# FFN opening of a vision transformer block: two row loads moved ahead of the weight load, destinations of the second wave moved behind the first split, gelu's table loaded by a small early activation

## What was changed

It has five parts. SyncE issues the loads of tiles 0 and 1 as soon as the first tile list exists and the first wave's sends have landed, ahead of the loads of the second layer's weights. VectorE's `destinations(1, ...)` and `tally(1)` no longer stand ahead of tile 0: parts 0 to 2 follow the first split, parts 3 and 4 and the tally lie in the slots of tile 0. ScalarE runs a small gelu activation ahead of the first tile, and turns its order of `norm_x(1)` and `high_x(0)` round. TensorE waits for the second wave's destinations at layer 2 of tile 1, not of tile 0. `UNIT_TILE` goes from 2 to 3, which moves the units and what follows from them (`HOT_TILE`, `SEND_TILE`, the second of `LIST_TILES`) by one tile.

```diff
--- before.py
+++ after.py
@@ -79,7 +79,8 @@
 WF = 2 * W1F + W2F
 SEND_FIRST = 8
 
-UNIT_TILE = 2
+UNIT_TILE = 3
+LOADS_AHEAD = 2
 UNITS = (WAVES[2] + 1) // 2
 HOT_TILE = UNIT_TILE + (UNITS + 1) // 2
 SEND_TILE = HOT_TILE + 4
@@ -888,6 +889,10 @@
                 wait(sp, z_done, i - 3)
                 sp.dma_start(xt[:, s, :, :].rearrange("p j c -> p (j c)"), x_rows(sp, i)).then_inc(x_in[s], 16)
 
+            sp.wait_ge(ready[0], 1)
+            sp.wait_ge(sent_rows[0], 16 * WAVES[0])
+            for i in range(LOADS_AHEAD):
+                load(i, i % 4)
             sp.wait_ge(wg_low, 1)
             sp.wait_ge(g_consts, 3)
             sp.wait_ge(pad_ready, 3)
@@ -895,9 +900,7 @@
             sp.wait_ge(g_logit, sum(GROUPS))
             for h in range(2):
                 sp.dma_start(w2s[:, h, :], wsplit[:, h * WF + 2 * W1F:(h + 1) * WF]).then_inc(w2_in, 16)
-            sp.wait_ge(ready[0], 1)
-            sp.wait_ge(sent_rows[0], 16 * WAVES[0])
-            for i in range(READY_TILES[0]):
+            for i in range(LOADS_AHEAD, READY_TILES[0]):
                 load(i, i % 4)
             sp.wait_ge(ready[1], 1)
             sp.wait_ge(sent_first, 16 * SEND_FIRST)
@@ -1129,9 +1132,6 @@
             for part in range(E + 1):
                 choose(1, part)
             scales(2)
-            for part in range(5):
-                destinations(1, part)
-            tally(1)
 
 
             def split_x(i, s):
@@ -1188,6 +1188,10 @@
 
             def last_wave(i, slot):
 
+                if i == 0 and slot < 2:
+                    destinations(1, 3 + slot)
+                if i == 0 and slot == 2:
+                    tally(1)
                 k = 3 * (i - HOT_TILE) + slot
                 if k == 0:
                     dve.wait_ge(u_logit, UNITS)
@@ -1228,6 +1232,8 @@
                     last_wave(i, 2)
 
             split_x(0, 0)
+            for part in range(3):
+                destinations(1, part)
             tile_loop(dve, tile, ready)
             output(NT - 1, (NT - 1) % 4, (NT - 1) % 2)
 
@@ -1324,9 +1330,10 @@
                     if counted and b == 3:
                         norm_unit(u + 2)
 
+            act.activation(padt[:, 0:1], bg2[:, 0:1], ACT.Gelu)
             norm_x(0, 0, 0, 1)
+            high_x(0, 0)
             norm_x(1, 1, 1, 1)
-            high_x(0, 0)
             tile_loop(act, tile, ready)
 
         @block.tensor
@@ -1403,6 +1410,7 @@
                 if b == 0:
                     if isinstance(i, int) and i == 0:
                         pe.wait_ge(w2_in, 32)
+                    if isinstance(i, int) and i == 1:
                         pe.wait_ge(dest_done[1], 1)
                     wait(pe, o_done, i - 1)
                 if b % 2 == 0:
```

## The computation

```python
def _L0_ffn_ref(x, Wg, bg, W1, b1, W2, b2):
    gate_logits = jnp.einsum('bte,en->btn', x, Wg) + bg
    top = jnp.argmax(gate_logits, axis=-1)
    h = jax.nn.gelu(jnp.einsum('bte,neh->nbth', x, W1) + b1[:, None, None, :], approximate=False)
    y = jnp.einsum('nbth,nhe->nbte', h, W2) + b2[:, None, None, :]
    onehot = jax.nn.one_hot(top, N_EXP, dtype=x.dtype)
    out = jnp.einsum('nbte,btn->bte', y, onehot)
    return out
...
h = _L0_tok_ref(x, L0_tok_W_proj, L0_tok_b_proj)
h = jnp.concatenate([jnp.broadcast_to(cls_tok, (h.shape[0], 1, h.shape[2])), h], axis=1)
h = h + _L0_attn_ref(_layernorm(h, axis=-1), ...)
h = h + _L0_ffn_ref(_layernorm(h, axis=-1), ...)
```

## Where the time went without the edit

| what | value |
|---|---|
| median time of three runs | 1458.04 us |
| the profiled execution | 1457.11 us, its span 1455.1 us |
| PE, DVE, ACT, POOL busy over the span | 91%, 80%, 58%, 42% |
| granted TensorE clock, 720 to 730 / 730 to 735 / 735 to 900 us | 0.50 / 0.77 / 1.00 |
| the first wave's last send begins | 709.96 us |
| sends: one row DMA, median from issue to landing (page, part 6) | 2.4 us |
| w2s loads issued (two) | 713.75 us |
| DMA share and rate, 715 to 720 us | 0.92, 378 GB/s |
| VectorE ends the third wave's scales / the second's destinations begin | 719.74 / 719.77 us |
| gelu's table load before the first gelu | 728.36 us, takes 1.28 us |
| ScalarE normalises a tile at | 855.35, 863.14, 870.93 us |
| GpSimd's stores of successive tiles begin at | 840.45, 848.52, 856.47, 864.54 us |
| PE busy, 750 to 900 us | 150.0 of 150 us |

### One profiled run, no edit

The page is one execution under the profiler, slowest core; times in us unless marked ns, Lnnn a source line. Parts: engine busy times, 40 slices in busy tenths (PEclk is TensorE's granted clock), DMA queues, the critical chain, the costliest instruction groups (busy, mean ns, idle before and its releaser), DMA issues. The chain is left out here.

```text
span 1455.1 us, 45668 instructions
## 1 busy us (share of the span) xinstructions
PE 1329.0 (91%) x14582; PEld 1267.8 (87%) x14582; DVE 1157.1 (80%) x2517; ACT 842.8 (58%) x1589; POOL 607.0 (42%) x659
## 2 busy tenths in 40 slices
PE   6999999999996999445499999999999999999996
PEld 5989999999996999335499999899998999999995
DVE  4788676766766888799889998998887888888884
ACT  3667555555553444256477776566665666666662
POOL 1122111211212666137477772377776333333333
PEclk9999999999998999655599999999999999999998
DMA  9755744555441555302323321233333221221120
GB/s 306 261 183 196 303 152 152 206 210 189 151 152 46 146 161 159 126 9 81 135 93 104 105 95 57 62 104 109 106 110 98 62 62 58 60 62 59 58 62 17
DMA packets 79359, 177.09 MB, mean 122 GB/s; under 512 B 11564, under 2 KB 60190, under 8 KB 78574
## 3 DMA queue, kind: packets, MB, share of 16 engines
q1 hardware_dynamic: 54786, 123.78, 25.8%
q0 software_dynamic: 19648, 40.12, 8.0%
q10 hardware_dynamic: 4780, 11.20, 2.3%
HBM read 129.46 MB, written 46.28 MB: 121 GB/s over the span
## 5 line engine op out<-in xcount | busy, mean ns | idle before, releaser
L1398 PE MATMUL cps<-H,w1s 128*128 128x256 f16 x3060 | 435.5, 274 | 2.5 <-DVE H L1141 2.5
L1414 PE MATMUL cps<-w2s,H 128*128 x3672 | 402.5, 246 | 4.2 <-DVE H L1141 4.2
L1289 ACT ACTIVATE H<-cps,b1s 128x256 f32<-128x256 f32 x612 | 288.1, 471 | 201.0 <-PE cps L1398 186.4
L1509 POOL DMA_INDIRECT out<-H x204 | 218.1, 1069 | 293.2 <-issue 292.5
L1414 PEld LDWEIGHTS cps<-w2s,H 128*128 128x128 f16 x3672 | 321.0, 98 | 19.9 <-issue 5.9
L1398 PEld LDWEIGHTS cps<-H,w1s 128*128 x3060 | 290.1, 98 | 26.5 <-issue 3.1
L314 PE MATMUL acc<-wp,xh 128*128 128x193 f16 x1176 | 291.6, 248 | 7.7 <-DVE xl L432 3.8
L316 PE MATMUL acc<-wp,xh 128*128 128x193 f16 x1176 | 292.1, 248 | 0.0
L317 PE MATMUL acc<-wp,xl 128*128 128x193 f16 x1176 | 291.4, 248 | 0.0
L432 DVE TENSOR_TENSOR xl<-tp,xh 128x896 f16<-128x896 f32 x168 | 183.0, 1089 | 119.1 <-ACT xh L228 118.7
L228 ACT ACTIVATE xh<-tp 128x896 f16<-128x896 f32 x168 | 154.0, 916 | 183.4 <-PE tp L297 178.7
(11 more groups left out here) (193 smaller groups left out, 1873.4 us busy)
## 6 DMA issues: line engine op xcount, KB each, us to landing
xr<-x SPq DMA_DIRECT2D x84, 896.0 KB, 4.5
H<-rows SPq DMA_DIRECT2D x102, 196.0 KB
skew<-kpad SPq DMA_DIRECT2D x48, 394.0 KB, 3.4
wsplit<-H ACTq DMA_DIRECT2D x1, 5376.0 KB, 15.1
out<-H POOLq DMA_INDIRECT x204
rows<-H,dest POOLq DMA_INDIRECT x197, 2.4
w1s<-wsplit SPq DMA_DIRECT2D x2, 1536.0 KB, 9.6
H<-w ACTq DMA_DIRECT2D x1, 2304.0 KB, 40.4
```

The costliest lines, as they stand in the source:

```text
L1289: act.activation(gel[:, b, :], ps[:, b % 3, 0:TS], ACT.Gelu, bias=b1s[:, bass.ds(NB * ex + b, 1)], scale=1 / WSCALE).then_inc(gel_done, 1)
L1398: mm = pe.matmul(o, w1s[:, h, bass.ds(ex * HID + part * W1F + b * P, P)], mov, start=(n == 0), stop=(n == 4))
L1414: mm = pe.matmul(o, g[:, s, b, t], w2s[:, h, bass.ds(ex * (NB * D) + b * D, D)], start=(b == 0 and j == 0 and n == 0), stop=(b == NB - 1 a ...
L1509: pool.indirect_dma_start(out=out_rows, out_offset=bass.IndirectOffsetOnAxis(ap=zi[:, slot, j:j + 1], axis=0), in_=z[:, slot, j, 0:D], in_ ...
```

## Expected

TensorE bounds the kernel from 727 us, a load chain its opening, GpSimd's sends tile 20; -6 us at the opening, +6 to +7.5 by tile 20, about +1 us in all: 1459.2 us, range 1455.6 to 1463.0.

## On the chip

The kernel needs nearly the same time, 0.34% more.

The changed kernel takes 1461.16 us, the median of 14 runs (1458.92 to 1465.52), against 1456.68 us for the kernel before, timed beside it (median of 14, 1454.37 to 1459.12). The ratio is 1.0034 with a 95% interval of 1.0027 to 1.0041: slower by about 4.5 us. The prediction gave 1459.2 us with a range of 1455.6 to 1463.0, which holds the time; it gave 0.68 to "within 0.2%" and 0.22 to the case that came.

A forecast was written before the change was run, and what follows sets the result against it.

The forecast's parts named there:

- within 0.2%: Whole kernel: time stays within 0.2% of the kernel before; chance 0.68.
- the case that came: Whole kernel: slower than before by over 0.2%; chance 0.22.
- about +1 us: Whole kernel: -6 at the opening, +6 to +7.5 by tile 20, the rest TensorE-bound as before.
- The opening gains 6 us: Opening: with tile 0's load ahead of the second layer's weights, layer 1 starts near 721 instead of 726.98, 6 us gained.
- The gelu table's load was mostly hidden: Opening, ScalarE: the gelu table's 1.28 us mostly hid before the change.
- The destinations end near 730.5 in place of 724.57 and GpSimd starts 6 us late: Second wave: tile 0's split, first gelu splits and residual go ahead of the destinations, so GpSimd's sends start 6 us later.
- GpSimd is saturated up to tile 20, ends 3.6 us later, and eats the gain there: Second wave's sends to tile 20: 2.4 us wait regained, tile 20 normalised 1.5 us later, TensorE 4 to 6 us ahead waits.
- ScalarE waits for the second wave's first eight sends before the units may begin: Tile 2: ScalarE's wait for the first eight sends loses some of the opening's lead; no separate size given.
- The rest is TensorE-bound as before: Behind tile 20: TensorE bounds the kernel as before, with nothing added to the sum.
- The strongest case for the other side: Destinations done by 726, GpSimd's rounds closer to 7.7 us, most of the 6 us stays: 1453.5 us; faster by over 0.2%: 0.1.

## Looking back

### Why the prediction was right in its time and wrong in where the time went

The kernel became slower by a ratio of 1.0034 (1.0027 to 1.0041), from 1456.68 to 1461.16 us. **The main cause is the unit shift: `UNIT_TILE` 3 in place of 2 moves the start of the third wave's sends by one tile, its last send comes 4.2 us later, and tile 56, which needs it, holds up the whole pipe.** That constant alone, put into the kernel before, made it 1460.69 us against 1456.88 (ratio 1.0025, 1.0016 to 1.0035). Starting the third wave's sends at tile 26 again in the changed kernel, with nothing else altered, brought 1457.3 us (ratio 0.9999, 0.999 to 1.0007). That the 6 us gained at the opening do not offset the loss has a second cause, which the prediction had: the second wave's destinations end 5.6 us later, so its sends do too, and tile 20 waits for them.

The prediction said 1459.2 us, "about +1 us" on the kernel before; its direction and range held. Its likeliest case, no change beyond 0.2%, did not come, and the rise was 4.5 us. That the time lies in the range is luck: the sum had no term for tile 56, where nearly the whole of the loss arose, and what it did have came to +0.4 us by tile 20. It was also set on the first three runs of the kernel before, 1458.04 us, where the median of 14 is 1456.68.

Times below are levelled by ScalarE's last instruction ahead of the changed part, since the untouched stages took 2.55 us more in the profiled execution after the change. The "units" are the pieces in which the third wave's gate logits are computed inside the tiles.

1. *The opening gains 6 us.* Right. Layer 1 started at 721.4 in place of 727.0 us. The reason given, that tile 0's load queues behind the second layer's weights, was only half: VectorE's destinations and tally ended at the same moment as that chain. With the early loads and the early gelu table, but the destinations left in front of the split, the high half was ready by 718.4 us in its trace and layer 1 still began level with the kernel before (kernel 1455.76 us, ratio 0.999, 0.998 to 1.0). Before, the high half was ready at 725.09 us and VectorE reached the split at 725.40. Two chains of equal length both have to be cut.

2. *The gelu table's load was mostly hidden.* Nothing speaks against it: all that the early loads and the early table brought together later on was 0.4 to 0.6 us. The load took 1.28 us in both traces, now beside the selection work of VectorE. The Trainium skill (ScalarE: Activation LUTs, What ACT_TABLE_LOAD costs) gives about 1283 ns for it, which this trace confirms; it adds a drain of about 1380 ns, and here the load began 0.02 us after the square root ended (716.44 to 716.46) and the next activation 0.01 us after the load, so no such gap was seen.

3. *The destinations end near 730.5 in place of 724.57 and GpSimd starts 6 us late.* Right: 730.2, and 5.7 us late.

4. *GpSimd is saturated up to tile 20, ends 3.6 us later, and eats the gain there.* Right in mechanism, a little smaller in size: the last send of the second wave came 2.8 us later, and tile 20 was normalised 0.4 us later than before, where the prediction had 1.5. The tiles had arrived there 3.4 us ahead, where it had 4 to 6. With all destinations in one piece behind the first split, GpSimd started 0.9 us late in place of 5.7 and the tiles kept 4.2 us of lead up to tile 55. That order lets VectorE begin the first gelu split 1.9 us later than in the changed kernel (726.3 in place of 724.4) and was worth 4.5 us of lead behind tile 20.

5. *ScalarE waits for the second wave's first eight sends before the units may begin.* Right: 2.44 us. With the units begun at tile 2 again in the changed kernel it waited 10.62 us, all tiles from number 3 on were over 4 us late, and the kernel took 1462.09 us (ratio 1.0038). The unit shift was needed for the late destinations, and cost its own time at tile 56.

6. *"The rest is TensorE-bound as before."* This step failed: it put everything behind tile 20 at nothing. The prediction looked at the second wave's boundary and not at the third's, where ScalarE already waited 3.94 us before the change. The numbers of that boundary: from the third wave's first send to its last GpSimd has hardly any room (133 sends and stores one behind the other in 178.85 us before, 1.34 us each), and the sends begin behind the store of a fixed tile. One tile later means a start 7.14 us later; two fewer stores fall into the stretch, 2 x 1.34 = 2.7 us; the shorter stretch, 175.91 us, gives 178.85 - 175.91 = 2.94 back, and 7.14 - 2.94 = 4.20 us are left, which is the shift of the last send. The wait for tile 56's rows grew from 3.94 to 7.70 us.

7. *What the stall adds.* The tiles were 0.30 us late before tile 56, 4.06 at it, and 5.73 from tile 59 on. The last 1.7 us came while the clock was low: TensorE stood idle for 5.73 us, and the granted clock was 0.50 in the first 5 us of work after it and 0.95 in the next 5, where before an idle of 1.96 us left it at 1.00. The size differs from trace to trace: with the unit shift alone an idle of 5.43 us was followed by 0.65 and 1.00, and only 0.7 us were lost behind tile 56. This is in line with the Trainium skill (TensorE: Matmul & The Clock Gate, HAM oscillation), which tells of an array that waits for a DMA long enough to be throttled and then starts the next work at half its clock.

The strongest case for the other side in the prediction was early enough destinations, with 1453.5 us. The runs show that it had one condition too few. Early destinations alone gave 1457.42 us (ratio 1.0, 0.9991 to 1.0009), because tile 56 took back 5.2 us; with all the second wave's destinations early and the third wave's sends begun at tile 26 as well the kernel took 1451.39 us against 1456.54 (5 runs, ratio 0.9964, 0.995 to 0.9978). In that kernel nothing behind tile 56 takes back what the opening gained: 4.1 us of lead at tile 55, 4.4 at the end.

What stays open: moving the destinations without the early loads was not tried. In the trace before, the high half was ready at 725.09 and the split began at 725.40, so little over 0.3 us could come of it at the opening; that is argued from the trace, not run. Nor was the unit shift taken back together with the early destinations, where it may no longer be needed. What the low clock alone costs after the stall is read from traces of one execution each (0.7 to 1.7 us), not from a run of its own.

### What to carry to other kernels

Where a pipeline has several handovers (here tiles 0, 20 and 56), work an opening gain through every one of them, and read each one's wait in the trace before: at one that already waits, tiles that arrive early gain nothing unless what they wait for comes earlier too, and what makes that later is passed on to the end. Look at what a constant feeds: `UNIT_TILE` was moved for the units' sake and carried the start of a saturated engine's work with it. And a sum of waits by group tells nothing of it, since here it fell from 12.3 to 11.4 us while the kernel became slower.

### What the runs showed of the hardware

- In the traces before and after, an indirect row send of 128 rows held GpSimd for 0.98 to 1.37 us, and most had 0.30 us between them; it was 1.34 us from start to start on the mean of the third wave's stretch. From the start of the last send to ScalarE's start on the loaded tile, where ScalarE waited for it, it was 5.5 us at tile 20 (868.42 to 873.89 after) and 6.3 to 6.5 us at tile 56 (1117.45 to 1123.93 before, 1124.20 to 1130.54 after); over all traces with such a wait it was 5.5 to 5.7 and 6.0 to 6.8 us. The Trainium skill (Perfetto Trace Analysis, DMA Instruction — SWDGE (GPSIMD)) says that the span shown for such an instruction ends with its descriptors, not with the data; the rows agree, with about 1 us on the engine and 2.4 us from issue to landing.
- After an idle of 1.96 us TensorE's granted clock was still 1.00, and so it was after one of 2.31 us (the changed kernel with the units begun at tile 2); after idles of 5.43 us (the unit shift alone) and 5.73 us (the changed kernel) it was 0.65 and 0.50 on average in the first 5 us of work. The prediction had the clock in no term of its sum.
- The untouched stages differed by up to 3.8 us from one profiled execution to another (offsets of -1.26 to +2.55 us). A difference of 5 us between two traces can be placed only after they are levelled at an instruction ahead of the change. The first wave's last send, which stands at 709.96 us before and 712.51 us after, gives the same 2.55 us for these two.
